# Edge loop of a two-layer graph network: stores of counts issued from SyncE's queue, in a new order of its loads and stores

### Which function is being tuned?

```python
def layer0(h, edge_attr, src, dst):
    aggr = segment_sum(h[src] + edge_attr, dst)
    return (1.0 + eps[0]) * h + relu(aggr @ W1 + b1) @ W2 + b2
def layer1(h, rows, cols):
    q, k, v = h[rows] @ qW, h[cols] @ kW, h[cols] @ vW      # four heads of 24
    exp_s = exp(clip(sum_d(q * k), -10.0, 10.0))            # per edge and head
    norms = segment_sum(exp_s, rows)[rows]
    return h + segment_sum(exp_s / (norms + 1e-08) * v, rows)
h = relu(layernorm(x)); x = x + layer0(h, edge_attr_96, src, dst)
h = relu(layernorm(x)); x = x + layer1(h, src, dst)
```

### What was edited?

The seven count stores a tile leave ScalarE's program. SyncE issues them, each behind a wait for the copies that it takes (`tp_used`). SyncE's order within a turn is new: the second half of the tile's attr loads (with a set of four register loads), the node store, the load of `xe`, two count stores, the first half of the attr loads of the next tile and its destinations (with another set of four register loads), and the five other count stores.

```diff
--- before.py
+++ after.py
@@ -549,28 +549,52 @@
                 sp.dma_start(q_d[:, at], qt[:, :]).then_inc(q_out, 16)
 
             with sp.If(fast == 1):
+                def firsts_of(b):
+                    return [sp.value_load(coarse_i[0:1, bass.ds(b * CPT + w, 1)], min_val=0, max_val=E - CWIN)
+                            for w in range(CPT)]
+
+                def load_attr(b, h, firsts):
+                    late(sp, attr_done[h], b)
+                    for w, first in enumerate(firsts):
+                        sp.dma_start(attr_w[:, h, w, :, :].rearrange("p k c -> p (k c)"),
+                                     attr[bass.ds(first, CWIN), :].rearrange("(h p k) c -> h p (k c)", h=2, k=CK)[h]
+                                     ).then_inc(attr_in[h], 16)
+
+                def load_first(b, par):
+                    firsts = firsts_of(b)
+                    late(sp, rel_ready, 2 * b - 2)
+                    load_attr(b, 0, firsts)
+                    for w, first in enumerate(firsts):
+                        sp.dma_start(dst_w[:, par, :, w, :],
+                                     dstf_d[bass.ds(first, CWIN)].rearrange("(h p k) -> p h k", h=2, k=CK)
+                                     ).then_inc(dst_in[par], 16)
+
+                def store_rows(st, at, store):
+
+                    last = min(2 * store + 1, NBATCH - 1)
+                    cols = slice(store * 8 * P, (tiles_of(last)[-1] + 1) * P)
+                    sp.wait_ge(tp_used, st * NBATCH + last + 1)
+                    sp.dma_start(count_rows[at, cols], rowsT[:, store % 4, 0:cols.stop - cols.start]
+                                 ).then_inc(rows_out[store % 4], 16)
+
                 def tile(b, par, windows, turns, node, attend):
+                    if turns:
+                        at = rows_of(sp, b - 1)
                     if windows:
-                        firsts = [sp.value_load(coarse_i[0:1, bass.ds(b * CPT + w, 1)], min_val=0, max_val=E - CWIN)
-                                  for w in range(CPT)]
-                        late(sp, rel_ready, 2 * b - 2)
-                        for h in range(2):
-                            if h == 1 and attend and not (isinstance(b, int) and b == 3):
-                                store_node(b - 4)
-                            late(sp, attr_done[h], b)
-                            for w, first in enumerate(firsts):
-                                sp.dma_start(attr_w[:, h, w, :, :].rearrange("p k c -> p (k c)"),
-                                             attr[bass.ds(first, CWIN), :].rearrange("(h p k) c -> h p (k c)", h=2, k=CK)[h]
-                                             ).then_inc(attr_in[h], 16)
-                            if h == 0:
-                                for w, first in enumerate(firsts):
-                                    sp.dma_start(dst_w[:, par, :, w, :],
-                                                 dstf_d[bass.ds(first, CWIN)].rearrange("(h p k) -> p h k", h=2, k=CK)
-                                                 ).then_inc(dst_in[par], 16)
+                        load_attr(b, 1, firsts_of(b))
+                    if attend and not (isinstance(b, int) and b == 3):
+                        store_node(b - 4)
                     if node:
                         load_xe(b - 2)
-                    if attend and not windows:
-                        store_node(b - 4)
+                    if turns:
+                        for store in range(2):
+                            store_rows(b - 1, at, store)
+                    if windows and not (isinstance(b, int) and b == NT - 1):
+                        load_first(b + 1, 1 - par)
+                    if turns:
+                        for store in range(2, NSTORE):
+                            store_rows(b - 1, at, store)
+                load_first(0, 0)
                 all_tiles(sp, tile)
                 store_node(NT - 1)
             with sp.Else():
@@ -902,11 +926,6 @@
                     act.wait_ge(tp_ready, n + 1)
                     act.activation(rowsT[:, buf, half:half + len(tiles) * P], tp[:, (par + batch) % 2, 0:len(tiles) * P],
                                    ACT.Copy).then_inc(tp_used, 1)
-                    if batch % 2 == 1 or batch == NBATCH - 1:
-                        cols = slice(store * 8 * P, (4 * batch + len(tiles)) * P)
-                        act.wait_ge(tp_used, n + 1)
-                        act.dma_start(count_rows[bass.ds(st * P, P), cols], rowsT[:, buf, 0:cols.stop - cols.start]
-                                      ).then_inc(rows_out[buf], 16)
 
                 def finish(st, par):
 
```

### What does the profiler show before the change?

How to read it: one execution, slowest core, us unless ns; L and a number is a source line. 1 busy time by engine, 2 the same in 40 slices (tenths; PEclk the granted TensorE clock), 3 DMA queues, 4 the chain that set the end, 5 groups by cost and what they waited for, 6 DMA issues and landing times. The chain is left out here.

```text
span 3162.5 us, 75616 instructions
## 1 busy us (share of the span) xinstructions
PE 2268.9 (72%) x23929; PEld 1088.6 (34%) x23929; DVE 2593.6 (82%) x3596; ACT 2406.5 (76%) x3935; POOL 1574.4 (50%) x991
## 2 busy tenths in 40 slices
PE   4488888888888876666666666666666666666666
PEld 3376667667766751111111111111111111111111
DVE  5766666666666639999999999999999999999998
ACT  0377777777777758888878888888888888788887
POOL 2400000000000006777777777777777777677776
PEclk9799999999999989999999999999999999999999
DMA  5577777777777753332333233332333233233332
GB/s 157 150 271 260 248 266 251 253 252 263 256 246 253 261 189 88 85 87 82 88 84 88 84 86 84 85 87 84 87 89 86 84 85 87 80 87 87 87 85 58
DMA packets 325588, 450.07 MB, mean 142 GB/s; under 512 B 119217, under 2 KB 286969, under 8 KB 325331
## 3 DMA queue, kind: packets, MB, share of 16 engines
q1 hardware_dynamic: 265628, 282.06, 31.1%
q10 hardware_dynamic: 58903, 163.27, 13.9%
q0 software_dynamic: 800, 1.64, 0.2%
HBM read 268.78 MB, written 178.07 MB: 141 GB/s over the span
## 5 line engine op out<-in xcount | busy, mean ns | idle before, releaser
L1268 POOL TENSOR_TENSOR wa<-wa,counts 128x896 f32<-128x896 f32 x686 | 1430.6, 2085 | 529.3 <-ACT wa L1248 529.3
L1182 PE MATMUL sca<-qb,kb 32*128 32x448 f32 x2744 | 710.5, 594 | 630.7 <-DVE wa L1316 611.6
L1285 DVE SCALAR_TENSOR_TENSOR wb<-scb,counts 128x896 f32<-128x896 f32 x686 | 749.1, 1092 | 69.9 <-issue 4.8
L1244 ACT ACTIVATE scb<-scb 128x896 f32<-128x896 f32 x686 | 618.8, 902 | 161.1 <-DVE scb L1311 161.0
L1316 DVE TENSOR_SCALAR wa<-sca 128x896 f32<-128x896 f32 x686 | 740.9, 1080 | 0.0
L1182 PE MATMUL scb<-qb,kb 32*128 32x448 f32 x2744 | 710.6, 594 | 0.0
L1248 ACT ACTIVATE wa<-wa 128x896 f32<-128x896 f32 x686 | 653.0, 952 | 18.0
L1195 PE MATMUL acc<-wb,vb 128*32 128x448 f32 x2744 | 655.2, 556 | 2.5 <-POOL wa L1268 2.5
L1195 PE MATMUL acc<-wa,vb 128*32 128x448 f32 x2744 | 655.2, 556 | 0.0
L1182 PEld LDWEIGHTS sca<-qb,kb 32*128 32x128 f32 x2744 | 207.7, 185 | 1180.0 <-DVE wa L1316 1144.3
L1003 PE MATMUL acc<-hpart,slab 128*128 128x288 f16 x2401 | 505.9, 290 | 70.5 <-ACT rowsT L903 70.2
(11 more groups left out here) (158 smaller groups left out, 1934.9 us busy)
## 6 DMA issues: line engine op xcount, KB each, us to landing
counts<-count_d SPq DMA_DIRECT2D x686, 224.0 KB, 2.5
count_d<-rowsT ACTq DMA_DIRECT2D x294, 512.0 KB, 3.3
attr_w<-in_edge_attr SPq DMA_DIRECT2D x392, 240.0 KB, 3.9
keys_d<-srct SPq DMA_DIRECT2D x1, 6875.0 KB
dst_w<-dstf_d SPq DMA_DIRECT2D x196, 5.0 KB, 4.1
count_d<-rowsT ACTq DMA_DIRECT2D x49, 64.0 KB, 3.3
q_d<-qt SPq DMA_DIRECT2D x49, 64.0 KB, 2.7
qb<-q_d SPq DMA_DIRECT2D x14, 224.0 KB, 2.6
```

The costliest lines, as they stand in the source:

```text
L1182: last = pe.matmul(bank, kb[32 * q:32 * q + 32, t * P:(t + 1) * P], qb[32 * q:32 * q + 32, par, :], start=True, stop=True)
L1244: act.activation(scb[:, (par + t) % 2, :, 0:CW], scb[:, (par + t) % 2, :, 0:CW], ACT.Exp, scale=-1.0).then_inc(exp_b, 1)
L1268: pool.tensor_tensor(wa[:, r, :, :], wa[:, r, :, :], cnt[:, t % C, :].unsqueeze(1).to_broadcast([P, 2, CW]), ALU.mult).then_inc(w_a, 1)
L1285: dve.scalar_tensor_tensor(out=wb[:, ring(t), :, :], in0=scb[:, (par + t) % 2, :, 0:CW], scalar=REST_LO, in1=cnt[:, t % C, :].unsqueeze(1) ...
```

### How fast was the old version?

| what | value |
|---|---|
| time, median of 3 runs | 3156.02 us (3154.86 to 3157.64) |
| the profiled execution | 3164.36 us, span 3162.5 us |
| busy share of the span: PE, DVE, ACT, POOL | 72%, 82%, 76%, 50% |
| 200 to 600 us: PE, DVE, ACT busy | 336.7, 247.3, 293.7 us of 400 |
| 200 to 600 us: granted clock, DMA share, rate | 0.99, 0.75, 257 GB/s |
| issue of `count_d` stores, from ScalarE | 294 of 512 KB and 49 of 64 KB, 3.3 us to landing |
| loads of `attr_w`, from SyncE | 392 of 240 KB, 3.9 us to landing |
| stores of `q_d`, from SyncE | 49 of 64 KB, 2.7 us to landing |
| one-hot builds, lines 745 and 748 | 566 and 686 ns each |

### Faster or slower?

New time over old: 1.0908, so slower.

| | before | after |
|---|---|---|
| time, median | 3156.83 us | 3444.27 us (3440.70 to 3446.46) |
| ratio | | 1.0908, interval 1.0889 to 1.0927 |
| span of the profiled execution | 3162.5 us | 3438.8 us |
| turn of the edge loop (spacing of the issues of `xh_d`, 200 to 1100 us) | 20.98 us (881.0 / 42) | 27.04 us (865.3 / 32) |
| TensorE's granted clock, 200 to 1100 us | 0.99 | 0.88 |

The kernel is 287 us slower, outside the range. The turn is 6.06 us longer. The last group of the edge loop starts at 1428.1 us where it started at 1147.9, 280 us later, and the spans differ by 276 us: the whole loss is in the edge loop.

A forecast was written before the change was run, and what follows sets the result against it. TensorE and ScalarE alternate in the edge loop, about 20.9 us a tile. A group 3.6 us late, less about 1.0 given back, was summed as 2.5 us in each of 45 tiles, about 110 us slower: 3262 us, range 3120 to 3330.

The forecast's parts named there:

- the range: Forecast time of the whole changed kernel: 3120 to 3330 us, around 3262 us.
- the direction: Whole kernel: slower, chance 0.72, by about 110 us; within 0.2% had 0.04, faster 0.24.
- this wait: Edge loop: VectorE's next write of xh waits for the later node store, putting TensorE's group 3.6 us late.
- The chain up to the store: SyncE, tile starting at 602.05: count stores until about 603.85, registers 606.85, attr issues 608.95, node store about 609.25.
- The price of the register loads: SyncE in each tile: four register loads take about 3.0 us, read from a gap between issues less its wait for TensorE.
- The landing: Node store of xh: lands 2.7 us after its issue, at 611.95, after which VectorE writes xh and makes the builds.
- the rest of the turn: Tile after TensorE's late group: freed of ScalarE's stores, it gives back about 1.0 us.
- ScalarE's relief: Edge loop: taking seven count stores off ScalarE gives back 1.0 to 2.5 us a tile where nothing else ends last.
- The strongest way to the other side: SyncE: cheap register loads land the node store about 3 us sooner; 1 to 2 us a tile won, about 3085 us; faster 0.24.

### Why the direction was right and the size was not

A turn is one pass of the edge loop; in it TensorE counts 16 groups, 0 to 15, and each pair of one-hot builds on VectorE serves two of them.

**The main cause**, shown: VectorE may not write `xh` of the next node until the store of the last one has landed, and the change put that store behind the turn's last count store, four register loads and four attr loads in SyncE's program. VectorE waits 7.0 us a turn for it, TensorE then waits for VectorE's fourth pair of builds, and the turn goes from 20.98 to 27.04 us. With nothing but a second buffer for `xh` the changed kernel took 3192.52 us instead of 3444.27: 252 of the 287 us. With nothing but the node store moved ahead of these loads it took 3188.65 us. The forecast named this wait, so the direction was right for the reason that it gave.

**The chain up to the store held.** The forecast had the last count stores out 1.8 us into the turn, 3.0 us of register loads, 2.09 us of attr issues and the node store at 7.2 us. Measured in one turn: 2.07, 3.18, 1.97 and 7.49. The price of the register loads was read rightly as what was left of a gap when its wait was taken off: with four loads left out in every second turn, that gap fell from about 3.5 to 0.19 us. The rows of the loads' own line, which the forecast did not use, show them outright: in 200 to 1100 us a `TENSOR_LOAD` took 0.26 to 0.98 us, 0.27 in the median, and with the register arithmetic behind it 3.18 / 4 = 0.80 us in the turn looked at. The Trainium skill ("DMA: Bandwidth & Descriptors", "Latency and other measured facts") gives about 600 ns as the floor of a `tensor_load`; the rows here do not agree, with a median of 0.27 us.

**The landing was under-sized.** 2.7 us was taken from the store of `qt`. In the turn shown, 3.56 us passed from the issue of the node store to the write of `xh` (1053.74 to 1057.30). Its own median to landing was 3.1 us before the change and is 3.6 after, directly behind four attr loads of 240 KB; with the node store moved ahead of them it is 2.3. The landing, 0.86 us longer, and 0.29 us in the steps up to the issue put group 6 at 12.70 us into the turn, not 11.55: 4.8 us late instead of 3.6.

**The step that failed is the rest of the turn, which was to give back 1.0 us.** It took 1.0 us more instead, because the forecast put the clock at nothing. After the stall of 5.8 us TensorE's granted clock was 0.50, its lower level of 1.2 GHz, where it had been 1.00. From group 6 to group 12 it took 9.97 us at the lower and then the full clock, 7.61 before: 2.4 us lost (1.0 us in another turn, where the clock came back sooner).

By the starts of TensorE's groups in 200 to 1100 us the mean over all whole turns says the same (us):

| stretch of the turn | before, 43 turns | after, 33 turns | difference |
|---|---|---|---|
| group 0 to group 6, with the stall | 7.89 | 13.04 | +5.15 |
| group 6 to group 12 | 7.65 | 9.61 | +1.96 |
| group 12 to the next turn | 5.42 | 4.41 | -1.01 |
| whole turn | 20.96 | 27.06 | +6.10 |

The forecast had +3.6 for the first and -1.0 for the rest (it wrote the sum as 2.5; it is 2.6, or 5 us in all). So ScalarE's relief came at the size that was forecast, 1.0 us behind group 12. As much again came ahead of group 5 (5.59 us from group 0 instead of 6.65) and was lost in the stall. Of the 3.5 us a turn by which the forecast fell short, 1.55 are the later group 6 and 1.96 the slower stretch behind it, which the forecast left out. With a second buffer for `xh`, where the stall just ahead of group 6 is gone, the same stretch took 7.54 us with the count stores on SyncE. The split between the stall and the clock is read from the trace; no run took one away without the other. The Trainium skill ("TensorE: Matmul & The Clock Gate", "What's actually happening") has the same two levels and ties the lower one to idle time; here the trace agrees, with 0.50 and 0.51 after stalls of 5.8 and 5.7 us in the two turns looked at.

**Order and queue cost more together than apart.** The new order without the stores cost 56 us (3213.53 against 3157.26), and with two buffers for `xh` nothing (3151.6). The stores on SyncE without the wait for `xh` cost 41 us (3192.52 against 3151.6). Together they cost 287: the stores hold SyncE up to the turn's end, so the register loads that could be done early come after it, and the wait of 2.1 us becomes 7.0.

**The strongest way to the other side did not hold either.** It said that with cheap register loads the node store would come in time and ScalarE's relief would win 1 to 2 us a turn, 3085 us in all. The register loads were not cheap, 3.18 us for four. With the wait for `xh` gone by a second buffer, TensorE did wait less for ScalarE's copies (33.2 us in 900, from 63.5), and still the kernel was 1.15% slower than before. SyncE's own time (turn less its waits) had grown from 12.4 us of 20.98 to 19.8 of 21.67, and loads with a deadline now stood behind stores that wait for the running turn. The next turn's destinations came late, and TensorE waited 97.2 us in 900 for the builds behind them; the short turns, with little of that wait, took 18.8 to 20.3 us, where 20.75 was the median before. Two attempts to free the destinations failed. Leaving out four register loads, some 3.2 us, in every second turn changed nothing (3193.49 us), but it took them out of the turns in which SyncE then waited for copies, and the late destinations came from the others; whether SyncE's own time is the limit stays open. Loading the destinations ahead of two count stores cleared their wait but made the count stores late: ScalarE waited 94.5 us in 900 for its copy buffers (3278.43 us). Whether some order of these 22 issues and 8 register loads wins the relief stays open; none that was tried did.

### What carries over to other kernels?

A store moved to another engine's queue takes its wait along, and all that stands behind it in that engine's program inherits the wait: before moving it, list the buffers whose release stands behind it, and where each is needed. Price register loads from the rows of their own line: a timeline of the queue shows them only as a gap. A stall of some microseconds in each turn should be charged with the slower TensorE after it as well, from rows at the lower clock.

### What was not expected of the hardware?

- One stall of 5.8 us a turn brought TensorE back at a granted clock of 0.50 for about 3 us in one turn and about 6 in another, and took the mean of the edge loop from 0.99 to 0.88. Before the change, too, the clock was 0.50 in 622 to 624 us, in a turn in which no wait of TensorE was longer than 1.19 us; that turn took 22.17 us.
- SyncE's issues are far from free: the row of one is 0.33 to 0.38 us in the median, and one follows another about 0.5 us later, with register arithmetic for the address between them (1.97 us for four attr loads, 0.54 us from one node store to the next). The 22 issues and 8 register loads of a turn filled about 19.3 us of SyncE's program in the changed kernel (27.04 less 254.4 / 33).
